# A nine-tap branch moved to VectorE for both halves of the last chunk, first combine weights spread by transposes, and a new order of items

### Which function is being tuned?

```python
def _L0_attn_ref(...):
    h = _linear(_rmsnorm(x, norm_w), in_w, in_b)      # 128 -> 512
    gate, val = (h[..., :DI], h[..., DI:])            # DI = 256
    gate = jax.nn.sigmoid(gate)
    a = _dwconv(val, dwa_k, dwa_b, 1, 2)              # 4 taps
    a = jnp.einsum('bld,ds->bls', a, A)
    a = jnp.einsum('bls,sd->bld', a, Bm)
    b = _dwconv(val, sym_k, sym_b, K_SYM // 2, K_SYM // 2)   # 9 taps
    b = _linear(jax.nn.silu(b), pw_w, pw_b)
    y = jnp.concatenate([_linear(a, ha_w, ha_b), _linear(b, hb_w, hb_b)], axis=-1)
    y = gate * _linear(y, fuse_w, fuse_b)
    return residual + _linear(y, out_w, out_b)
...
def _L0_ffn_ref(...):
    probs = jax.nn.sigmoid(x @ router_w.T + expert_bias[None, :])
    top_w, top_idx = jax.lax.top_k(probs, TOP_K)
    top_w = top_w / (jnp.sum(top_w, axis=-1, keepdims=True) + 1e-09) * ROUTED_SCALE
    combine = combine.at[jnp.arange(T)[:, None], top_idx].set(top_w)
    h1 = jax.nn.silu(jnp.einsum('th,eih->eti', x, w_gate))   # 160 experts, 64 wide
    routed = jnp.einsum('eti,ehi->th', h1 * combine.T[:, :, None], w_down)
    shared = jax.nn.silu(x @ w_gate_shared.T) @ w_down_shared.T
    return (routed + shared).reshape(B, S, H)
...
h = _layernorm(x, axis=-1) * (1 + ca) + sa
x = x + ga * _L0_attn_ref(h, ...)
h = _layernorm(x, axis=-1) * (1 + cb) + sb
x = x + gb * _L0_ffn_ref(h, ...)
```

### What was edited?

DVE now makes the nine taps for both halves of chunk 3 (item names get the half: `tap0:3`), on two value products; the constant that the first tap of half 0 adds is made once by a product and copied into the room of the tap weights, which are free by then. The combine weights of the first two expert steps no longer come back by DMA: ScalarE copies each weight to 64 columns, TensorE transposes that into PSUM, and DVE multiplies from there. The statistics of chunks 2 and 3, taken together before, are taken one by one. The order of the items in the opening and in the steps is new, in large part; of the opening only its last part is shown.

```diff
+FIRST = 2
...
-BYDVE = (0, 2, 3)
+BYDVE = ((0, 1), (2, 1), (3, 0), (3, 1))
...
-        0: ((6, "split_hi"),),
-        1: ((2, "nb"), (7, "split_hi"), (7, "split_lo"), (1, "gate"),),
-        3: ((1, "wo"),),
-        4: ((1, "base0"), (8, "split_hi"), (8, "split_lo"),),
-        5: ((1, "ya0"), (1, "tanh0"), (1, "base1"),),
-        6: ((1, "ya1"), (1, "tanh1"), (9, "split_hi"), (9, "split_lo"),),
-        7: ((1, "yb0"), (2, "t1a"), (2, "t1b"),),
-        8: ((1, "yb1"), (1, "gy0"), (1, "gy1"), (10, "split_hi"),),
-        9: ((10, "split_lo"),),
-        10: ((2, "hm"),),
-        11: ((1, "o0"), (2, "ha"), (11, "split_hi"), (11, "split_lo"),),
-        12: ((1, "o1"), (2, "square"),),
-        13: ((1, "x2"), (2, "rms"),),
-        14: ((1, "bn"), (12, "split_hi"), (12, "split_lo"),),
-        15: ((1, "rstd2"), (2, "hi"),),
-        16: ((1, "nb2"), (2, "low"),),
-        17: ((13, "split_hi"), (13, "split_lo"),),
-        18: ((1, "t2a"), (1, "t2b"), (2, "turn"),),
-        19: ((2, "hnT"),),
-        20: ((14, "split_hi"), (14, "split_lo"), (2, "val"),),
-        21: ((1, "turn2"), (2, "tap0"),),
-        22: ((1, "xh"), (2, "tap1"), (2, "conv0:0:1"), (15, "split_hi"), (15, "split_lo"),),
-        23: ((2, "tap2"), (2, "conv0:1:2"),),
-        24: ((1, "xl"), (16, "split_hi"), (16, "split_lo"),),
-        25: ((2, "tap3"), (2, "conv0:2:3"),),
-        26: ((1, "logit"), (1, "shup"), (2, "tap4"), (2, "conv0:3:5"), (2, "tap5"), (17, "split_hi"),),
-        27: ((1, "prob"), (17, "split_lo"), (2, "tap6"),),
-        28: ((1, "ss"), (2, "conv0:5:6"),),
-        29: ((1, "max"),),
-        30: ((1, "swap"), (2, "conv0:6:7"), (18, "split_hi"), (18, "split_lo"),),
-        31: ((1, "cw"),),
-        32: ((1, "sum"), (19, "split_hi"), (19, "split_lo"),),
-        33: ((1, "norm"), (2, "tap7"), (2, "conv0:7:8"),),
-        34: ((1, "cT"), (2, "tap8"), (2, "conv0:8:9"),),
-        35: ((1, "cT_sb"), (1, "c_out"),),
-        36: ((2, "silu0"),),
-        37: ((2, "silu1"),),
+        0: ((5, "split_lo"),),
+        2: ((2, "nb"), (1, "conv1:8:9"),),
+        3: ((1, "silu0"), (7, "split_hi"),),
+        5: ((2, "t1a"),),
+        7: ((6, "split_lo"),),
+        8: ((2, "t1b"), (7, "split_lo"), (8, "split_hi"), (1, "ya0"),),
+        12: ((8, "split_lo"),),
+        14: ((9, "split_hi"),),
+        15: ((9, "split_lo"), (2, "hm"),),
+        17: ((10, "split_hi"), (10, "split_lo"), (1, "silu1"), (11, "split_hi"),),
+        18: ((11, "split_lo"), (1, "ya1"), (1, "gate"), (1, "tanh0"),),
+        19: ((12, "split_hi"),),
+        21: ((12, "split_lo"),),
+        22: ((1, "tanh1"), (2, "ha"), (13, "split_hi"),),
+        23: ((2, "square"), (1, "yb0"), (13, "split_lo"), (2, "rms"),),
+        25: ((2, "hi"), (1, "gy0"), (14, "split_hi"), (2, "low"), (14, "split_lo"), (1, "yb1"), (1, "gy1"),),
+        27: ((1, "o0"), (1, "o1"), (1, "x2"), (2, "turn"), (15, "split_hi"), (1, "bn"), (16, "split_hi"), (1, "rstd2"),),
+        28: ((1, "nb2"), (2, "hnT"),),
+        29: ((2, "tap1:0"), (2, "val1"), (1, "t2a"), (1, "t2b"), (15, "split_lo"),),
+        30: ((1, "turn2"), (1, "xh"), (2, "conv0:0:1"), (1, "xl"), (16, "split_lo"),),
+        31: ((2, "conv0:1:2"), (17, "split_hi"), (17, "split_lo"), (1, "logit"),),
+        32: ((1, "prob"), (1, "max"), (2, "conv0:2:3"), (2, "base0"), (1, "swap"),),
+        33: ((18, "split_hi"), (1, "cw"), (18, "split_lo"), (2, "conv0:3:4"), (1, "sum"), (2, "conv0:4:6"), (1, "shup"),),
+        35: ((1, "norm"), (3, "stat"), (1, "ss"),),
+        36: ((1, "c_out"), (2, "conv0:6:7"),),
+        37: ((1, "cT"), (2, "tap1:1"), (19, "split_hi"), (19, "split_lo"), (1, "cT_sb"),),
+        38: ((3, "nb"), (2, "z"),),
+        39: ((2, "tap1:2"),),
     },
     {
-        0: ((2, "z"),),
-        1: ((2, "zh"),),
-        2: ((2, "zl"),),
-        3: ((2, "zmv"), (2, "wo"),),
-        4: ((2, "gate"), (2, "base0"),),
-        5: ((2, "ya0"), (2, "tanh0"), (2, "base1"),),
-        6: ((2, "ya1"), (2, "tanh1"),),
-        7: ((2, "yb0"), (3, "t1a"),),
-        8: ((2, "yb1"), (2, "gy0"), (3, "t1b"),),
-        9: ((2, "gy1"),),
-        10: ((3, "hm"),),
-        11: ((2, "o0"), (3, "ha"),),
-        12: ((2, "o1"), (3, "square"),),
-        13: ((2, "x2"), (3, "rms"),),
-        14: ((2, "bn"),),
-        15: ((2, "rstd2"), (3, "hi"),),
-        16: ((2, "nb2"), (3, "low"),),
-        17: ((2, "t2a"),),
-        18: ((2, "t2b"), (3, "turn"),),
-        19: ((3, "hnT"),),
-        20: ((2, "turn2"), (3, "val"),),
-        21: ((3, "tap0"),),
-        22: ((2, "xh"), (3, "tap1"), (3, "conv0:0:1"),),
-        23: ((3, "tap2"), (3, "conv0:1:2"),),
-        24: ((2, "xl"),),
-        25: ((3, "tap3"), (3, "conv0:2:3"),),
-        26: ((2, "logit"), (2, "shup"), (3, "tap4"), (3, "conv0:3:4"),),
-        27: ((2, "prob"), (3, "tap5"), (3, "conv0:4:5"), (3, "tap6"), (3, "conv0:5:6"),),
-        28: ((2, "ss"), (2, "max"),),
-        29: ((2, "swap"), (3, "conv0:6:7"),),
-        31: ((2, "cw"),),
-        32: ((2, "sum"),),
-        33: ((2, "norm"), (3, "tap7"), (3, "conv0:7:8"),),
-        34: ((2, "cT"), (3, "tap8"), (3, "conv0:8:9"),),
-        35: ((2, "cT_sb"), (2, "c_out"),),
-        36: ((3, "silu0"),),
-        37: ((3, "silu1"),),
+        0: ((2, "conv0:7:8"), (2, "tap1:3"), (2, "zh"),),
+        2: ((3, "t1a"), (2, "zl"), (2, "conv0:8:9"), (2, "wo"), (2, "tap1:4"), (2, "tap1:5"),),
+        4: ((2, "zmv"),),
+        5: ((3, "t1b"), (2, "base1"), (3, "hm"),),
+        6: ((2, "gate"),),
+        7: ((3, "ha"), (2, "tap1:6"),),
+        8: ((2, "silu0"),),
+        10: ((3, "square"),),
+        11: ((2, "tap1:7"), (2, "tap1:8"), (2, "ya0"), (3, "rms"),),
+        13: ((3, "hi"),),
+        15: ((3, "low"), (2, "silu1"),),
+        16: ((2, "yb0"), (2, "ya1"),),
+        17: ((2, "tanh0"), (2, "yb1"), (2, "tanh1"), (2, "gy0"), (2, "gy1"),),
+        18: ((2, "o0"), (3, "turn"),),
+        21: ((3, "hnT"), (2, "o1"),),
+        22: ((2, "x2"), (2, "bn"),),
+        23: ((2, "rstd2"),),
+        24: ((2, "nb2"), (3, "symb"),),
+        25: ((3, "val0"), (2, "t2a"),),
+        27: ((3, "tap0:0"), (2, "t2b"),),
+        28: ((2, "turn2"), (2, "xh"), (2, "xl"),),
+        30: ((3, "tap0:1"), (2, "logit"), (2, "prob"), (2, "shup"), (2, "max"), (2, "swap"), (2, "cw"),),
+        31: ((3, "val1"), (3, "tap0:2"), (2, "sum"),),
+        33: ((3, "tap0:3"),),
+        34: ((2, "norm"),),
+        35: ((3, "tap0:4"), (3, "tap0:5"), (2, "cT"), (2, "cT_sb"),),
+        36: ((3, "z"), (3, "zh"), (2, "c_out"),),
+        39: ((3, "tap0:6"),),
     },
     {
...
+        1: ((3, "base0"),),
+        2: ((2, "ss"), (3, "zl"), (3, "tap0:7"), (3, "tap0:8"), (3, "tap1:0"),),
+        11: ((3, "tap1:1"),),
+        12: ((3, "zmv"), (3, "tap1:2"),),
+        13: ((3, "silu0"), (3, "gate"), (3, "tap1:3"), (3, "tap1:4"),),
+        14: ((3, "tap1:5"),),
+        15: ((3, "tap1:6"), (3, "tap1:7"),),
+        16: ((3, "tanh0"), (3, "tap1:8"),),
+        17: ((3, "wo"), (3, "ya0"),),
+        19: ((3, "silu1"),),
+        21: ((3, "yb0"), (3, "ya1"),),
+        22: ((3, "gy0"),),
+        23: ((3, "tanh1"), (3, "yb1"), (3, "gy1"),),
+        25: ((3, "o0"), (3, "base1"), (3, "o1"), (3, "x2"), (3, "bn"),),
+        26: ((3, "rstd2"), (3, "nb2"),),
+        29: ((3, "t2a"),),
+        30: ((3, "t2b"),),
+        31: ((3, "turn2"), (3, "xh"),),
+        32: ((3, "xl"),),
+        34: ((3, "logit"), (3, "shup"), (3, "prob"), (3, "max"), (3, "swap"), (3, "cw"), (3, "c_out"), (3, "sum"),),
+        36: ((3, "norm"),),
+        37: ((3, "cT"), (3, "cT_sb"),),
+        39: ((3, "ss"),),
     },
     {},
 )
 
 
...
-def by_dve(c):
-
-    return sum(b < c for b in BYDVE)
+def by_dve(c, q):
+
+    return sum(b < (c, q) for b in BYDVE)
 
 
...
+    att(1, "conv0:0:1")
     setup(11)
-    att(1, "zmv")
-    att(1, "conv0:0:6")
-    split_hi(0)
     att(0, "table")
+    att(1, "zh")
+    att(1, "conv0:1:2")
+    att(1, "conv1:0:1")
     att(0, "nb2")
-    split_lo(0)
+    att(1, "conv1:1:2")
+    att(1, "conv0:2:3")
+    att(0, "c_out")
     att(0, "t2a")
     att(0, "t2b")
-    split_hi(1)
+    att(1, "wo")
     att(0, "turn2")
-    att(1, "conv0:6:9")
     att(0, "xh")
+    split_lo(0)
+    att(1, "conv0:3:4")
     split_lo(1)
+    att(1, "zl")
+    att(1, "conv0:4:6")
+    split_hi(2)
     att(0, "xl")
+    att(1, "conv1:2:3")
     att(0, "logit")
+    att(1, "conv1:3:5")
+    att(0, "prob")
+    split_lo(2)
+    att(0, "max")
     att(0, "shup")
-    att(0, "prob")
+    att(0, "swap")
+    att(1, "conv1:5:6")
+    att(0, "cw")
+    att(1, "conv1:6:7")
     att(0, "ss")
-    att(1, "silu0")
-    att(1, "conv1:0:5")
-    att(0, "max")
-    att(0, "swap")
-    att(0, "cw")
+    att(1, "zmv")
+    att(1, "conv0:6:8")
+    split_hi(3)
     att(0, "sum")
-    split_hi(2)
-    split_hi(3)
+    att(1, "conv0:8:9")
+    split_hi(4)
     att(0, "cT")
+    split_lo(3)
+    att(0, "c0")
+    split_lo(4)
+    att(1, "conv1:7:8")
+    att(0, "c1")
```

(221 more changed lines are left out.)

### What does the profiler show before the change?

The page is one execution under the profiler, slowest core; times in us unless marked ns, Lnnn a source line. Parts: engine busy times, 40 slices in busy tenths (PEclk is TensorE's granted clock), DMA queues, the critical chain, the costliest instruction groups (busy, mean ns, idle before and its releaser), DMA issues.

```text
span 537.6 us, 7260 instructions
## 1 busy us (share of the span) xinstructions
PE 519.5 (97%) x2474; PEld 246.2 (46%) x2474; DVE 483.1 (90%) x609; ACT 419.5 (78%) x685; POOL 33.4 (6%) x57
## 2 busy tenths in 40 slices
PE   7888999989999999999999999999999999999996
PEld 5344444434444444544444444544444444444442
DVE  6877999999999997999889997899989989999995
ACT  6558997989797867798597876688899777777774
POOL 6110200410000000120000000020000000000000
PEclk9899999999999999999999999999999999999999
DMA  8895654545544764546535755446645756656650
GB/s 275 302 383 231 230 186 157 187 143 182 156 158 147 253 201 132 180 158 198 180 121 170 226 188 186 158 156 202 200 169 195 231 194 222 199 196 200 205 183 20
DMA packets 33595, 102.92 MB, mean 191 GB/s; under 512 B 3732, under 2 KB 8984, under 8 KB 33560
## 3 DMA queue, kind: packets, MB, share of 16 engines
q1 hardware_dynamic: 33560, 102.47, 57.2%
HBM read 99.57 MB, written 2.36 MB: 190 GB/s over the span
## 4 chain that ended last, share of the span: by engine, by line
PE 76%; DVE 12%; ACT 7%; issue 5%; POOL 1%; ACTq 0%; DVEq 0%; POOLq 0%
PE bank L1137 24%; PE bank L1138 23%; PE bank L1139 23%; DVE g_all L1104 2%; DVE s_all L1108 2%; ACT s_all L797 1%; ACT g_all L816 1%; PE bank L1276 1%; PE bank L1286 1%; DVE attw L1022 1%; DVE w L947 1%; PE bank L1132 1%; PE bank L1360 1%; ACT L797 1%; ACT L774 1%
## 5 line engine op out<-in xcount | busy, mean ns | idle before, releaser
L797 ACT ACTIVATE s_all<-bank 128x512 f32<-128x512 f32 x320 | 189.5, 595 | 83.8 <-PE bank L1139 80.3
L1104 DVE TENSOR_TENSOR g_all<-s_all,g_all 128x1024 f16<-128x1024 f32 x160 | 195.6, 1223 | 35.7 <-ACT g_all L816 35.2
L1108 DVE TENSOR_TENSOR s_all<-s_all,c_all 128x1024 f32<-128x1024 f32 x160 | 195.2, 1220 | 0.0
L816 ACT ACTIVATE g_all<-s_all 128x1024 f16<-128x1024 f32 x160 | 168.4, 1052 | 2.7 <-DVE s_all L1108 2.6
L1137 PE MATMUL bank<-g_all,w 128*128 128x512 f16 x320 | 121.3, 379 | 2.9 <-DVE g_all L1104 2.9
L1137 PE MATMUL bank<-x_h,w 128*128 128x512 f16 x320 | 121.4, 379 | 2.4 <-ACT s_all L797 2.2
L1138 PE MATMUL bank<-g_all,w 128*128 128x512 f16 x320 | 121.3, 379 | 0.0
L1139 PE MATMUL bank<-g_all,w 128*128 128x512 f16 x320 | 121.3, 379 | 0.0
L1139 PE MATMUL bank<-x_l,w 128*128 128x512 f16 x320 | 121.3, 379 | 0.0
L1138 PE MATMUL bank<-x_h,w 128*128 128x512 f16 x320 | 121.3, 379 | 0.0
L1137 PEld LDWEIGHTS bank<-g_all,w 128*128 128x128 f16 x320 | 31.3, 98 | 43.5 <-DVE g_all L1104 7.2
(11 more groups left out here) (221 smaller groups left out, 373.3 us busy)
## 6 DMA issues: line engine op xcount, KB each, us to landing
c_all<-combine SPq DMA_DIRECT2D x160, 512.0 KB, 3.9
w<-w_dram SPq DMA_DIRECT2D x20, 512.0 KB, 10.6
combine<-cT SPq DMA_DIRECT2D x4, 256.0 KB, 3.6
out_dram<-res SPq DMA_DIRECT2D x3, 256.0 KB, 2.5
s_all<-mats_dram SPq DMA_DIRECT2D x1, 640.0 KB, 5.7
attw<-symT_dram SPq DMA_DIRECT2D x1, 576.0 KB, 6.7
c_all<-symT_dram SPq DMA_DIRECT2D x1, 576.0 KB, 7.6
mod<-rows_mod SPq DMA_DIRECT2D x1, 576.0 KB, 4.4
```

The costliest lines, as they stand in the source:

```text
L797: a(sr[J % SRING][:, q * L:(q + 1) * L], U[q][:], ACT.Silu, scale=1.0 / ES).then_inc(s["s_done"], 1)
L816: a(gh[n % GRING], sr[n % SRING], ACT.Copy).then_inc(s["hi_set"], 1)
L1104: e.tensor_tensor(gl[n % GRING], sr[n % SRING], gh[n % GRING], ALU.subtract).then_inc(s["lo_set"], 1)
L1108: e.tensor_tensor(sr[J % SRING], sr[J % SRING], cr[J % CRING], ALU.mult).then_inc(s["gm"], 1)
```

### What were the times without the change?

| | |
|---|---|
| median of 3 runs | 540.15 us (539.52 to 541.37) |
| profiled execution | 539.89 us, span 537.6 us |
| TensorE (PE) busy | 519.5 us, 97% |
| DVE busy | 483.1 us, 90% |
| ScalarE (ACT) busy | 419.5 us, 78% |
| granted TensorE clock, mean | 0.997 |
| chain that ended last, by engine | PE 76%, DVE 12%, ACT 7%, issue 5% |

### What happened to the run time?

Run time went down by 1.6%.

The changed kernel takes 531.88 us (median of 4 runs, 531.59 to 532.94) beside 540.76 us for the kernel before on the same chip (4 runs): ratio 0.9841, 95% interval 0.9816 to 0.9867. It is 8.9 us faster.

The account below looks back on a forecast made before the run. DVE was taken to bound about 73 to 117 us, TensorE most of the rest: 540.1 - 2.9 (net TensorE) - 1.5 (DVE stretch) + 1.5 (bunched items), near 537.2 us; predicted 537.0 us, range 531 to 542.5.

Parts of the forecast that it names:

- the products that leave TensorE: Chunk 3's first convolution half: 28 products leave TensorE, 6.2 us; three value-half products and one constant product return, 0.9 us.
- the opening and chunk 0: First two steps' fp32 transposes cost TensorE 2.4 us; the DVE-bound stretch, about 73 to 117 us, gains 1.5 us.
- the 16 transposes: On TensorE, for the first two steps: fp32 transposes added, taking 2.4 us by the existing transposes.
- fewer items on DVE: Where DVE binds, six chunk 2 taps (4.5 us) and chunk 1's base items leave, two splits enter: 1.5 us gain.
- 1.5 us given back for bunched items: Chunks 1 and 2: DVE nearly as full as TensorE; logits, probabilities and maxima in one step make TensorE wait, 1.5 us.
- some 5 us of idle DVE time: Each 40 us of chunks 1 and 2 has this idle, so most of nine added taps' 6.7 us should be hidden.
- six of chunk 2's taps: Of chunk 2's nine taps, these (4.5 us) leave the stretch that DVE binds, from about 73 to 117 us.
- The other side: DVE becomes the limit in chunks 1 and 2, its 6.7 us showing in full: about 543 us; slower given 0.20.

### Why the change was faster, and by more than predicted

**The main cause.** The new order of items together with two mechanisms: the combine weights of the first two steps spread by transposes, without the trip through DRAM, and nine more taps on DVE, which take 24 products net from TensorE. No part does it alone. The new order without them takes 540.99 us, ratio 1.0013 (0.9997 to 1.0028) to the kernel before. The mechanisms in the old order take 547.15 us, or 543.06 us with the one colliding item moved. In the new order, putting the branch back on TensorE costs 6.0 us (537.91 us) and loading the first weights by DMA again costs 4.5 us (536.4 us). Both numbers are differences from 531.88 us; in the profiled spans they are 5.1 and 5.0 us.

By stage of the profiled executions: the new order alone starts the expert steps 2.4 us sooner and makes chunk 0 3.2 us longer, as DVE now waits 4.3 us for the weights; from chunk 1 on it changes 0.6 us. The transposed weights take 5.4 us out of chunk 0 (126.4 to 121.0 us, with and without the branch): 4.3 us by step 6, and 1.1 us that come with the clock at step 28 (last section). With them the steps start at 56.9 and 57.0 us instead of 55.4 and 56.6. The branch takes 5.2 us out of chunks 1 and 2 (241.5 to 236.3 us, with and without the transposes).

**The direction was right, the size was not.** The prediction was 537.0 us, 3.1 us below the 540.1 us that it started from, and the change brought 8.9 us. The measured time is near the lower end of the range of 531 to 542.5 us.

**Right: the products that leave TensorE.** The prediction counted 28 out, 4 in, 0.22 us each. With half 0 of chunk 3 back on TensorE the span is 5.1 us longer, all of it in chunks 1 and 2 (chunk 0 is as long to within 0.1 us). The rows to read this from were those of the kernel before from 200 to 240 us: TensorE busy 40.00 of 40 us, DVE 35.0.

**Wrong, the largest miss: the opening and chunk 0.** The prediction charged 2.4 us for the 16 transposes (the busy time of the like ones in the profile before), gave the transposed weights no gain, and set 1.5 us against them for fewer items on DVE. That makes 0.9 us of loss up to the start of chunk 1. Measured were 3.0 us of gain: 0.8 in the opening and 2.2 in chunk 0, a miss of 3.9 us. By their start times the transposes take 1.8 us. The expert steps start 0.8 us sooner in spite of them, thanks to the order: without transposes it reaches step 0 at 55.4 and 56.6 us in two executions. And without them DVE waits 4.4 us for the DMA that brings the weights back, and the time from step 0 to step 6 is 4.3 us longer. The prediction didn't ask what the trip through DRAM would cost once the items that covered it were moved. Before the change, five weight splits and the statistics of two chunks stood on DVE between the weights and their first use, and DVE never waited for the DMA. The new order moves them: with the transposes, chunk 0 falls from DVE busy 122.7 of 123.2 us to 116.5 of 121.0, with the same 566 products on TensorE. That room is only usable because the weights arrive without the DMA: with it, chunk 0 of the new order takes 126.4 us. A part of the 2.2 us may be luck: chunk 0 of the changed kernel has a gap of 2.0 us in TensorE's work, which cost no clock in the profiled execution; behind this gap, 2.0 us in two other kernels of this order and 2.8 us in a third, chunk 0 lost 1.1 us.

In the kernel that loads the first weights by DMA, transfers of 32, 64 and 256 KB just ahead of that load took 2.0, 1.7 and 2.0 us from issue to landing, so most of that time doesn't go with the size. The Trainium skill ("DMA: Bandwidth & Descriptors", section "Anatomy of one DMA — SWDGE (gpsimd) path") says of DMAs that GpSimd issues that most of their fixed time of about 2 us is the receipt of the write and not its setup. Those here are issued by SyncE; their time is near that figure, and no run here shows how it divides.

**Wrong: 1.5 us given back for bunched items.** The prediction expected that a DVE nearly as full as TensorE, with logits, probabilities and maxima in one step, would make TensorE wait in chunks 1 and 2. It was nearly as full (29.96 of 30 us from 300 to 330 us), and TensorE's idle time in these chunks stayed at 0.0 and 0.3 us. The two chunks gave 4.9 us where the sum allowed 3.8. The reading behind it was also loose: that each 40 us of chunks 1 and 2 has some 5 us of idle DVE time rests on the one stretch from 200 to 240 us; the others from 200 to 440 us have 2.1 to 7.2. And it counted six of chunk 2's taps out of chunk 0 but not into chunk 1, so that chunks 1 and 2 have 15 taps more and not nine; DVE is busy 8.3 us more there (223.1 and 214.8 us).

**The other side, not reached but real.** The prediction named as a rival a DVE that becomes the limit through the added taps, with 543 us. In the new order this doesn't happen. With the taps in the old order, one in each step, it does: the chain comes back to DVE every 2.93 us, TensorE's twelve products take 2.59 us, and chunks 1 and 2 last 241.5 us, as before the change, with 24 products fewer. The changed order leaves tapless steps between the taps. Only one placing in the old order was tried, so it isn't shown that none would do. Nor was the new order of chunks 1 and 2 tried apart from that of the opening and chunk 0, nor each of the two mechanisms alone in the old order.

**Another part of the order that pays.** Chunk 1's gate products write the banks in which the second step's weights now stand. The new order has them in step 18 instead of step 1. Put back to step 1 in the changed kernel, this one item costs 4.8 us by the ratios of 0.993 and 0.9841: 2.7 us of idle TensorE, and products 0.43 us apart behind it.

### What carries over to other kernels?

Ask of a new way round a DMA what covered the DMA so far: while work stands there the new way may be worth nothing, and once that work is moved it may be worth the whole wait (here 4.4 us on DVE, and 4.3 us of the way to step 6). Price work that leaves a saturated engine by its issue distance, but check the receiving engine step by step: a mean with 5 us to spare in 40 doesn't help where each step holds one item too many (2.93 against 2.59 us). When a buffer gets a new tenant, look for items of an in-order engine that must now wait for it, as everything behind them waits too.

### What did the runs show of the hardware beyond what was expected?

- A gap of 2.7 us in TensorE's work (from the last product's end at 60.0 us to 62.7 us), in the changed kernel with the gate products in step 1, was followed, after four products, by ones 0.43 us apart until 66.8 us, and by a granted clock of 0.83 in both stretches of 5 us. Such a number is a mean over products at the two levels of 2.4 GHz (0.22 us apart) and 1.2 GHz (0.43 us). The Trainium skill ("TensorE: Matmul & The Clock Gate", section "What's actually happening") states these two states and that an idle engine falls to the lower one; the run agrees. But a gap of 2.9 us at 64.1 us, in the kernel with the first weights loaded by DMA, was followed by products 0.22 us apart and a granted clock of 1.00.
- The clearest case is one and the same gap of 2.0 us, late in chunk 0 of the new order. In the changed kernel (at 130.6 us) and in the one with the half back on TensorE, products 0.22 us apart and a granted clock of 1.00 followed. In the two kernels that load the first weights by DMA (at 134.5 and 133.3 us) seven distances of 0.43 us followed soon in each, with a granted clock of 0.72 and 0.66 from 135 to 140 us, and what was left of chunk 0 took 1.1 us more. So the same gap costs clock in one execution and nothing in another. What decides it, and how much of the spread between runs it makes, isn't shown.
- In this kernel a nearly saturated second engine doesn't slow the first by itself: DVE at 29.96 of 30 us left TensorE without a gap.
